# A GRU solved in turns: scan and step of h in two halves of the rows, and the sums over them in halves

## The chip, the core and the metric

The kernel runs on one core of a Trainium2 chip. Its time is the device time of one execution in microseconds (us), as the median of several. The engines of the core named here are TensorE (PE in the profile; its weight loads are PEld), VectorE (DVE), ScalarE (ACT), GpSimd (POOL) and SyncE (SP, which issues DMAs).

## What is computed

The input x has 2 streams of 2048 steps and 512 features. A mixture of experts is added to it, and then a GRU runs over time in each stream, 2048 steps from a state of zero; its states are added to x. The change touches the GRU alone:

```
def step(h, xs):
    xzt, xrt, xht = xs
    z = jax.nn.sigmoid(xzt + h @ U_z + vz)
    r = jax.nn.sigmoid(xrt + h @ U_r + vr)
    hh = jnp.tanh(xht + r * h @ U + vh)
    h_new = (1.0 - z) * h + z * hh
    return (h_new, h_new)
```

## The kernel before, in words

The mixture of experts and the products of the input with the GRU's input weights (the "shares") come first. The function `gru` then works without a step-by-step loop over time. It takes a chunk of 128 steps of both streams (b = 0, 1) at once, 16 chunks in all, and solves it by turns 0 to 6: with the states of the turn before, the gates of all 128 steps are computed as matrix products, and with these gates one scan along time gives new states. Chunk 0 is written out; chunks 1 to 15 are one hardware loop, so in them the values that semaphore waits compare with depend on the loop's counter.

Data lie feature-major: 512 features are KD = 4 rows of 128 partitions, each row with its 128 steps (in keep, gain and the states 130 columns, ROW, the outer two at the chunk's borders). One scan over [128, 4 x 130] does all four rows in one instruction, as the border columns reset it.

In turns 0 to 2 the sums are made anew: ScalarE or TensorE seeds a PSUM bank with the share, and TensorE adds 16 products of 128x128x128 (`add`, called by `total`), over 4 output blocks m and 4 input rows k. From turn 4 on (EXACT = 3, FINE = 3 turns) a sum isn't made anew: only the product with the **step** of h, new state less the one before, is added to the bank. So in turns 4, 5 and 6 TensorE waits in `total` for `h_step_done` and multiplies `h_step(b, k)` (L1388).

For each stream VectorE does, in turns 3 to 5: gain = z * candidate (L1698), the scan (L1633), the step of h (L1709), each waiting for the one before by a semaphore. Ahead of the step lies also `free(k + 1)`, a wait on ScalarE's squares of the steps of the chunk before. In turns 4 and 5, whose reset gate is new (RESETS), VectorE starts with `reset_states` for both streams: a product r * h (L1665), and its step (L1668), for which C's sum waits. For turn 6 `reset_states` is one product of r and the step of h (L1673), done for a stream right behind its step. In turn 6 two copies of the border column (L1705) follow the scan.

The order on TensorE is written out in `turn`. In turn 4: R and Z of stream 0, a low part of stream 1 (16 products with u_lo), R of stream 1, another low part, C of stream 0, Z and C of stream 1. In turn 5 the same without low parts. In turn 6: Z and C of stream 0, Z of stream 1, a seed, C of stream 1, more seeds for turn 0. ScalarE turns each sum into a gate: reset (L1543), z and keep (L1551, L1552), candidate (L1557), and in between squares the steps (L1534) for the check of convergence.

Of the kernel before, what the change touches and what calls it, by code (L numbers as in the profile page):

```python
# [5 lines left out]
ALU = mybir.AluOpType  # L6
# [10 lines left out]
KD = D // P  # L17
# [23 lines left out]
FINE = TURNS - 1 - EXACT  # L41
RESETS = (1, 3, 4, 5)
LOW = 2048.0
R, Z, C = range(3)
ROW = CH + 2
CHECKS = FINE + 1
# [1240 lines left out]
def gru(nc, g, out):  # L1287
# [4 lines left out]
    with ExitStack() as ctx:  # L1292
# [45 lines left out]

        resets = lambda c, k: c * len(RESETS) + sum(t <= k for t in RESETS)

        def all_chunks(eng, turn):

            for k in range(TURNS):
                turn(0, k, False)
            with eng.Fori(0, CHUNKS - 1) as c:
                for k in range(TURNS):
                    turn(c + 1, k, True)

        with nc.Block() as block:
            @block.sync  # L1350
            def _(sp):
                for b in streams:
                    sp.sem_inc(y_done[b], 1)
                    sp.sem_inc(y_stored[b], 16)
                    sp.dma_start(share_in[b][:], shares[b * CHUNKS]).then_inc(share_loaded[b], 16)

                sp.wait_ge(g.stored, 3 * 16 * (TILES + 1))
                sp.wait_ge(g.guess_stored, GUESS_STORES * 16 * TILES)
                with sp.Fori(0, CHUNKS // PER_TILE) as i, sp.Fori(0, PER_TILE) as q:
                    c = i * PER_TILE + q  # L1360

                    after_c = (c + 1) % CHUNKS
                    for b in streams:
                        sp.wait_ge(y_done[b], c + 1)
                        sp.dma_start(x_add[b][:], g.x1_t[b * (TILES // B) + i]
                                     [:, :, bass.ds(q * CH, CH)]).then_inc(x_add_loaded[b], 16)
                    for b in streams:
                        sp.wait_ge(h_done[b], TURNS * c + 1)
# [12 lines left out]

            @block.tensor
            def _(pe):
                def add(to, weights, columns):

                    for m in range(KD):
                        for k in range(KD):
# [13 lines left out]
                def turn(c, k, followed):  # L1401
# [15 lines left out]
                    def total(b, gate, done):  # L1417
                        if first:
                            pe.wait_ge(first_seeded[b], (Z, C).index(gate) + 1)
                        if k == EXACT:  # L1420
                            pe.wait_ge(seeded[b], 3 * c + (R, Z, C).index(gate) + 1)
                        if gate == C:
                            if k == 0:
                                pe.wait_ge(guess_loaded[b], 2 * 16 * (c + 1))
                            elif k <= EXACT:
                                pe.wait_ge(rh_done[b], c * EXACT + k)
                            else:
                                pe.wait_ge(rh_step_done[b], c * FINE + k - EXACT)
                            step = guess_rh[b][:] if k == 0 else rh16[b][:] if k <= EXACT else rh_step(b, k)
                        elif k == 0:  # L1430
                            pe.wait_ge(guess_loaded[b], 2 * 16 * (c + 1))
                            step = guess[b][:]
                        elif k <= EXACT:
                            pe.wait_ge(h_done[b], n)
                            step = before(h16[b])
                        else:
                            pe.wait_ge(h_step_done[b], c * FINE + k - EXACT)
                            step = h_step(b, k)
# [184 lines left out]
            def _(dve):  # L1623
# [6 lines left out]
                def scan(to, keep, gain):  # L1630

                    flat = lambda t: t[:].rearrange("p k t -> p (k t)")
# [16 lines left out]
                def turn(c, k, followed):  # L1649
# [7 lines left out]
                    def reset_states(b, k):  # L1657
                        if k in RESETS:
                            dve.wait_ge(r_done[b], resets(c, k))
                        if k <= EXACT:  # L1660
                            dve.wait_ge(h_done[b], c * TURNS + k)
                            nc.vector.tensor_tensor(rh16[b][:], r16[b][:], before(h16[b]), ALU.mult
                                                    ).then_inc(rh_done[b], 1)
                        elif k in RESETS:
# [4 lines left out]
                                                    rh16[b][:] if k == EXACT + 1 else product(b, k - 1)[:],  # L1669
                                                    ALU.subtract).then_inc(rh_step_done[b], 1)  # L1670
                        else:
                            dve.wait_ge(h_step_done[b], c * FINE + k - EXACT)
# [10 lines left out]
                    for b in streams:  # L1683
# [13 lines left out]
                        else:  # L1697
                            nc.vector.tensor_tensor(after(gain[b]), z[b][:], cand[b][:], ALU.mult  # L1698
                                                    ).then_inc(gain_done[b], 1)
                            dve.wait_ge(gain_done[b], n + 1)  # L1700
                            scan(state(b, k), keep[b], gain[b]).then_inc(h_done[b], 1)
                            dve.wait_ge(h_done[b], n + 1)
                            if k == TURNS - 1:
                                for to in (gain16, gain):
                                    nc.vector.tensor_copy(to[b][:, :, 0:1], state(b, k)[:, :, CH:CH + 1]  # L1705
                                                          ).then_inc(begun[b], 1)
                            else:
                                free(k + 1)
                                nc.vector.tensor_tensor(h_step(b, k + 1), before(state(b, k)),  # L1709
                                                        before(h16[b] if k == EXACT else state(b, k - 1)), ALU.subtract  # L1710
                                                        ).then_inc(h_step_done[b], 1)
                        if k + 1 < TURNS and k + 1 not in RESETS:
                            reset_states(b, k + 1)

# [285 lines left out]
```

## Time and profile before

| what | value |
|---|---|
| median of 3 runs | 2073.39 us (2072.81 to 2074.5) |
| the profiled execution | 2070.41 us, of it the span of the profile 2068.6 us |
| mean granted TensorE clock | 0.979 |
| TensorE busy | 1873.7 us, 91% of the span |
| VectorE busy | 1229.2 us, 59% |
| ScalarE busy | 963.4 us, 47% |
| L1633, the scans | 224 instructions, 278.1 us |
| L1388 over the steps, TensorE | 4096 products, 254.8 us, idle before them 76.5 us |

The GRU stage fills the last 40% of the span, from about 1250 us. Busy time is a sum over a stage; which engine sets the time must be read from the order of the instructions. In the timeline an instruction's line has its start and duration, its engine and line, what it writes and reads, and in brackets the idle time of its engine before it with what ended it. Equal neighbours of one engine are merged ("x32").

### The profile page before, as it was taken

Reading aid. Unit: us, or ns where it says so; the run is one execution under the profiler, and the core shown is the slowest. Engines: PE = TensorE matmul, PEld = TensorE weight load, DVE = VectorE, ACT = ScalarE, POOL = GpSimd, SP = SyncE. Lnnn points to the kernel's source line nnn. Section 1 sums busy time; section 2 is a strip of 40 time slices with the busy share of each in tenths; the row PEclk is TensorE's granted clock in tenths of the full one; section 3 lists DMA queues with packets and bytes.
Section 4 is the critical chain, followed back from the end, with each engine's and each line's share of the span. In section 5 each row is a group of like instructions: output and inputs, shape, how many; then the busy total and the mean of one; then the engine's idle time right before and its main releaser. Section 6 shows DMA issues by size and latency. Waiting matters only on the chain. (4 is left out here: it accounts for less than half of the span.)

```text
span 2068.6 us, 41662 instructions
## 1 busy us (share of the span) xinstructions
PE 1873.7 (91%) x16645; PEld 1590.8 (77%) x16645; DVE 1229.2 (59%) x2034; ACT 963.4 (47%) x1639; POOL 189.7 (9%) x243
## 2 busy tenths in 40 slices
PE   6899999999998999968998988888888888888886
PEld 5688888888877888836776767888888888888785
DVE  5562333323336555544555546888888888888887
ACT  5410111101115555532354245777777777777776
POOL 0037400000000111141221100000000000000000
PEclk9999999999999999989999999999999999999999
DMA  7487611011125444446675643111111111111112
GB/s 275 186 323 260 237 41 41 5 36 41 41 65 190 153 152 153 136 172 237 217 246 185 210 166 103 63 61 61 61 61 61 61 61 61 61 61 61 61 61 71
DMA packets 144135, 248.08 MB, mean 120 GB/s; under 512 B 43110, under 2 KB 80486, under 8 KB 138171
## 3 DMA queue, kind: packets, MB, share of 16 engines
q1 hardware_dynamic: 125578, 186.46, 26.8%
q0 software_dynamic: 18480, 60.57, 8.2%
q8 instruction: 52, 0.85, 0.2%
q14 instruction: 25, 0.20, 0.0%
HBM read 131.91 MB, written 115.08 MB: 119 GB/s over the span
## 5 line engine op out<-in xcount | busy, mean ns | idle before, releaser
L1388 PE MATMUL gate_b<-steps,u_hi 128*128 128x128 f16 x4096 | 254.8, 219 | 76.5 <-DVE steps L1709 72.3
L1388 PEld LDWEIGHTS gate_b<-steps,u_hi 128*128 128x128 f16 x4096 | 230.4, 98 | 96.5 <-DVE steps L1709 85.6
L1633 DVE TENSOR_TENSOR_SCAN h_b<-keep_b,gain_b 128x520 f32<-128x520 f32 (+1 forms) x224 | 278.1, 1242 | 15.5 <-DVE gain_b L1690 3.0
L621 DVE TENSOR_TENSOR work<-work,sh_factor 128x512 f32<-128x512 f32 x64 | 44.0, 688 | 347.1 <-PE sh_factor L417 327.1
L468 ACT ACTIVATE work<-sh_up 128x512 f32<-128x512 f32 x64 | 38.3, 598 | 445.1 <-PE sh_up L417 445.1
L1388 PE MATMUL gate_b<-h_b,u_hi 128*128 128x128 f16 x2560 | 166.5, 219 | 13.9 <-DVE h_b L1633 11.0
L1388 PEld LDWEIGHTS gate_b<-h_b,u_hi 128*128 128x128 f16 x2560 | 147.2, 97 | 35.8 <-DVE h_b L1633 32.8
L1085 PE MATMUL in_bank<-in_x_lo,w_hi 128*128 128x512 f32 x384 | 152.9, 398 | 0.0
L1129 ACT ACTIVATE shares_kept<-in_bank,gate_bias 128x512 f32<-128x512 f32 x48 | 32.9, 685 | 189.7 <-PE in_bank L1086 175.7
L922 DVE TENSOR_TENSOR hidden_parts<-rt_x_turn,hidden_parts 128x512 fp32r<-128x512 f32 x71 | 49.1, 692 | 102.1 <-ACT hidden_parts L879 102.1
L1551 ACT ACTIVATE x_cols<-gate_b 128x512 f32<-128x512 f32 x128 | 76.5, 597 | 68.6 <-PE gate_b L1388 68.6
L1265 DVE TENSOR_SCALAR shares_kept<-in_bank,gate_bias 128x512 f32<-128x512 f32 x48 | 35.9, 749 | 117.5 <-PE in_bank L1086 117.5
L1388 PE MATMUL gate_b<-rh_b,u_hi 128*128 128x128 f16 x1536 | 101.8, 219 | 0.0
L415 PE MATMUL sh_up<-shared_parts 128*128 128x512 f32 x256 | 99.7, 389 | 0.9 <-PEq L140 0.9
L415 PE MATMUL sh_out<-hidden_parts,shared_parts 128*128 128x512 f32 x256 | 99.7, 389 | 0.0
L417 PE MATMUL sh_up<-shared_parts 128*128 128x512 f32 x256 | 99.6, 389 | 0.0
L416 PE MATMUL sh_up<-shared_parts 128*128 128x512 f32 x256 | 99.6, 389 | 0.0
L417 PE MATMUL sh_out<-hidden_parts,shared_parts 128*128 128x512 f32 x256 | 99.6, 389 | 0.0
L415 PE MATMUL sh_factor<-shared_parts 128*128 128x512 f32 x256 | 99.6, 389 | 0.0
L416 PE MATMUL sh_factor<-shared_parts 128*128 128x512 f32 x256 | 99.6, 389 | 0.0
L417 PE MATMUL sh_factor<-shared_parts 128*128 128x512 f32 x256 | 99.6, 389 | 0.0
L416 PE MATMUL sh_out<-hidden_parts,shared_parts 128*128 128x512 f32 x256 | 99.6, 389 | 0.0
(257 smaller groups left out, 4367.1 us busy)
## 6 DMA issues: line engine op xcount, KB each, us to landing
share_in_b<-input_shares SPq DMA_DIRECT2D x34, 768.0 KB, 6.9
input_shares<-shares_kept SPq DMA_DIRECT2D x24, 1024.0 KB, 4.5
x_sorted<-work SPq DMA_DIRECT2D x1, 18432.0 KB, 48.0
x_cols<-x_sorted SPq DMA_DIRECT2D x71, 256.0 KB, 2.6
routed_rows<-x_cols POOLq DMA_DIRECT2D x71, 256.0 KB, 2.4
work<-in_x_dram SPq DMA_DIRECT2D x8, 1024.0 KB, 5.8
work<-in_x_dram POOLq DMA_DIRECT2D x32, 256.0 KB, 3.1
shared_t<-x_cols SPq DMA_DIRECT2D x8, 1024.0 KB, 5.3
```

What stands on the lines that cost most here:

```text
L415: nc.tensor.matmul(to, a_hi, b_hi, start=begin and k == 0, stop=False)
L416: nc.tensor.matmul(to, a_hi, b_lo, start=False, stop=False)
L417: ins = nc.tensor.matmul(to, a_lo, b_hi, start=False, stop=end and k == len(slots) - 1)
L468: nc.scalar.activation(bent[j % 2], up[j % 2][:], ACT.Silu).then_inc(bent_done, 1)
L621: nc.vector.tensor_tensor(hidden[j % 2], bent[j % 2], factor[j % 2][:], ALU.mult).then_inc(hid_step, 1)
L922: nc.vector.tensor_tensor(x_lo[n % 2], x_turn[n % 2][:], x_hi[n % 2].bitcast(F32), ALU.subtract).then_inc(x_split, 1)
L1085: nc.tensor.matmul(to, g.w_hi[:, c, k, cut], x_lo[q][:, k, :], start=False, stop=False)
L1129: nc.scalar.activation(shares[:, :, c, m, :], bank[n % banks][:], ACT.Identity, bias=g.gate_bias[:, c, m, b:b + 1]).then_inc(kept_a, 1)
L1265: nc.vector.tensor_scalar(shares[:, :, c, m, :], bank[n % banks][:], g.gate_bias[:, c, m, b:b + 1], None, ALU.add).then_inc(kept_v, 1)
L1388: ins = nc.tensor.matmul(to[:, m, :], weights[:, k, m * P:(m + 1) * P], columns[:, k, :], start=False, stop=m == KD - 1 and k == KD - 1, s ...
L1551: nc.scalar.activation(z[b][:], bank[b][Z][:], ACT.Sigmoid)
L1633: return nc.vector.tensor_tensor_scan(flat(to), flat(keep), flat(gain), 0.0, ALU.mult, ALU.add)
```

## The change

In turns 3 to 5 the scan and the step of h are done for rows 0 and 1 of the four and then for rows 2 and 3: scan, step, scan, step. Each of the four instructions has half of the elements. `h_done` rises twice in these turns and `h_step_done` twice for each step, so the values waited for are counted anew (`scans`, HALVES). The wait of `free` goes ahead of the first scan. TensorE's sums over the step (R and Z in turns 4 and 5, Z in turn 6) are multiplied in two passes over the four output blocks: the 8 products of input rows 0 and 1 after the first half is done, those of rows 2 and 3 after the second. The sum of C isn't split; nor are turns 0 to 2 and the scan of turn 6.

```
--- before.py
+++ after.py
@@ -41,6 +41,8 @@
 FINE = TURNS - 1 - EXACT
 RESETS = (1, 3, 4, 5)
 LOW = 2048.0
+SCANS = TURNS + FINE
+HALVES = 2
 R, Z, C = range(3)
 ROW = CH + 2
 CHECKS = FINE + 1
@@ -1338,6 +1340,9 @@
 
         resets = lambda c, k: c * len(RESETS) + sum(t <= k for t in RESETS)
 
+
+        scans = lambda c, k: c * SCANS + k + 1 + (HALVES - 1) * min(max(k - EXACT + 1, 0), FINE)
+
         def all_chunks(eng, turn):
 
             for k in range(TURNS):
@@ -1365,7 +1370,7 @@
                         sp.dma_start(x_add[b][:], g.x1_t[b * (TILES // B) + i]
                                      [:, :, bass.ds(q * CH, CH)]).then_inc(x_add_loaded[b], 16)
                     for b in streams:
-                        sp.wait_ge(h_done[b], TURNS * c + 1)
+                        sp.wait_ge(h_done[b], SCANS * c + 1)
                         sp.dma_start(guess[b][:], guesses[b * CHUNKS + after_c]).then_inc(guess_loaded[b], 16)
                         sp.dma_start(guess_rh[b][:], guesses_rh[b * CHUNKS + after_c]).then_inc(guess_loaded[b], 16)
                     for b in streams:
@@ -1381,10 +1386,10 @@
 
             @block.tensor
             def _(pe):
-                def add(to, weights, columns):
+                def add(to, weights, columns, rows=range(KD)):
 
                     for m in range(KD):
-                        for k in range(KD):
+                        for k in rows:
                             ins = nc.tensor.matmul(to[:, m, :], weights[:, k, m * P:(m + 1) * P], columns[:, k, :],
                                                    start=False, stop=m == KD - 1 and k == KD - 1,
                                                    skip_group_check=True)
@@ -1431,11 +1436,15 @@
                             pe.wait_ge(guess_loaded[b], 2 * 16 * (c + 1))
                             step = guess[b][:]
                         elif k <= EXACT:
-                            pe.wait_ge(h_done[b], n)
+                            pe.wait_ge(h_done[b], scans(c, k - 1))
                             step = before(h16[b])
                         else:
-                            pe.wait_ge(h_step_done[b], c * FINE + k - EXACT)
-                            step = h_step(b, k)
+
+                            pe.wait_ge(h_step_done[b], HALVES * (c * FINE + k - EXACT - 1) + 1)
+                            add(bank[b][gate], g.u_hi[:, gate], h_step(b, k), range(KD // HALVES))
+                            pe.wait_ge(h_step_done[b], HALVES * (c * FINE + k - EXACT))
+                            add(bank[b][gate], g.u_hi[:, gate], h_step(b, k), range(KD // HALVES, KD)).then_inc(done[b], 1)
+                            return
                         add(bank[b][gate], g.u_hi[:, gate], step).then_inc(done[b], 1)
 
                     def low(b, gate, turns):
@@ -1627,9 +1636,9 @@
                         nc.vector.memset(t[b][:, :, 0:ROW:ROW - 1], 0.0).then_inc(cleared, 1)
                 dve.wait_ge(cleared, 4 * B)
 
-                def scan(to, keep, gain):
-
-                    flat = lambda t: t[:].rearrange("p k t -> p (k t)")
+                def scan(to, keep, gain, rows=slice(0, KD)):
+
+                    flat = lambda t: t[:, rows].rearrange("p k t -> p (k t)")
                     return nc.vector.tensor_tensor_scan(flat(to), flat(keep), flat(gain), 0.0, ALU.mult, ALU.add)
 
                 def changed(count):
@@ -1658,7 +1667,7 @@
                         if k in RESETS:
                             dve.wait_ge(r_done[b], resets(c, k))
                         if k <= EXACT:
-                            dve.wait_ge(h_done[b], c * TURNS + k)
+                            dve.wait_ge(h_done[b], scans(c, k - 1))
                             nc.vector.tensor_tensor(rh16[b][:], r16[b][:], before(h16[b]), ALU.mult
                                                     ).then_inc(rh_done[b], 1)
                         elif k in RESETS:
@@ -1669,7 +1678,7 @@
                                                     rh16[b][:] if k == EXACT + 1 else product(b, k - 1)[:],
                                                     ALU.subtract).then_inc(rh_step_done[b], 1)
                         else:
-                            dve.wait_ge(h_step_done[b], c * FINE + k - EXACT)
+                            dve.wait_ge(h_step_done[b], HALVES * (c * FINE + k - EXACT))
                             nc.vector.tensor_tensor(rh_step(b, k), r[b][:], h_step(b, k), ALU.mult
                                                     ).then_inc(rh_step_done[b], 1)
 
@@ -1698,17 +1707,21 @@
                             nc.vector.tensor_tensor(after(gain[b]), z[b][:], cand[b][:], ALU.mult
                                                     ).then_inc(gain_done[b], 1)
                             dve.wait_ge(gain_done[b], n + 1)
-                            scan(state(b, k), keep[b], gain[b]).then_inc(h_done[b], 1)
-                            dve.wait_ge(h_done[b], n + 1)
                             if k == TURNS - 1:
+                                scan(state(b, k), keep[b], gain[b]).then_inc(h_done[b], 1)
+                                dve.wait_ge(h_done[b], scans(c, k))
                                 for to in (gain16, gain):
                                     nc.vector.tensor_copy(to[b][:, :, 0:1], state(b, k)[:, :, CH:CH + 1]
                                                           ).then_inc(begun[b], 1)
                             else:
                                 free(k + 1)
-                                nc.vector.tensor_tensor(h_step(b, k + 1), before(state(b, k)),
-                                                        before(h16[b] if k == EXACT else state(b, k - 1)), ALU.subtract
-                                                        ).then_inc(h_step_done[b], 1)
+                                for half, rows in enumerate((slice(0, KD // HALVES), slice(KD // HALVES, KD))):
+
+                                    scan(state(b, k), keep[b], gain[b], rows).then_inc(h_done[b], 1)
+                                    dve.wait_ge(h_done[b], scans(c, k) - HALVES + half + 1)
+                                    nc.vector.tensor_tensor(h_step(b, k + 1)[:, rows], before(state(b, k))[:, rows],
+                                                            before(h16[b] if k == EXACT else state(b, k - 1))[:, rows],
+                                                            ALU.subtract).then_inc(h_step_done[b], 1)
                         if k + 1 < TURNS and k + 1 not in RESETS:
                             reset_states(b, k + 1)
```

## Rows read from the trace of the kernel before

**Rows 1.** Busy time by engine, granted clock, DMA share, GB/s, over the GRU stage.

```profile
1244.00:2068.60 824.60, 718.66 (x11105) 652.70 (x11105) 677.34 (x1038) 591.14 (x1030) 0.00 (x0) 0.99 0.19 64
```

**Rows 2.** Groups of VectorE's instructions in the GRU stage: count, busy us, mean ns, idle.

```profile
L1633 DVE TENSOR_TENSOR_SCAN h_b<-keep_b,gain_b 128x520 f32<-128x520 f32 x128 | 158.9, 1241 | 4.4
...
L1709 DVE TENSOR_TENSOR steps<-h_b 128x512 f16<-128x512 f32 x96 | 66.5, 692 | 7.4
...
L1705 DVE CAST gain_b<-h_b 128x4 f16<-128x4 f32 x32 | 5.6, 176 | 1.1
```

**Rows 3.** Waits in the GRU stage: us in total, times, longest us.

```profile
PE gate_b L1388 <- DVE steps L1709: 72.3, 78, 1.6
```

**Rows 4.** Timeline, turns 3 to 4 of a chunk: start us, us, instruction, idle before.

```profile
1723.87 1.24 DVE L1633 TENSOR_TENSOR_SCAN h_b<-keep_b,gain_b 128x520 f32<-128x520 f32 x1
...
1725.25 0.69 DVE L1709 TENSOR_TENSOR steps<-h_b 128x512 f16<-128x512 f32 x1
...
1725.86 0.68 DVE L1698 TENSOR_TENSOR gain_b<-x_cols 128x512 f32<-128x512 f32 x1
...
1726.00 1.96 PE L1388 MATMUL gate_b<-steps,u_hi 128*128 128x128 f16 x32 [0.41 <-DVE steps L1709]
...
1726.57 1.24 DVE L1633 TENSOR_TENSOR_SCAN h_b<-keep_b,gain_b 128x520 f32<-128x520 f32 x1
...
1727.85 0.69 DVE L1709 TENSOR_TENSOR steps<-h_b 128x512 f16<-128x512 f32 x1
...
1728.46 0.69 DVE L1665 TENSOR_TENSOR rh_b<-x_cols,h_b 128x512 f32<-128x512 f32 x1
...
1728.69 1.06 PE L1388 MATMUL gate_b<-steps,u_hi 128*128 128x128 f16 x16
...
1729.78 0.60 ACT L1543 ACTIVATE x_cols<-gate_b 128x512 f32<-128x512 f32 x1 [0.70 <-PE gate_b L1388]
...
1730.28 1.90 ACT L1534 ACTIVATE area<-steps 128x2048 f16<-128x2048 f16 x1
...
1732.79 0.69 DVE L1698 TENSOR_TENSOR gain_b<-x_cols 128x512 f32<-128x512 f32 x1 [0.96 <-ACT x_cols L1557]
```

**Rows 5.** Timeline, turns 4 to 5 of the same chunk.

```profile
1739.56 2.95 PE L1388 MATMUL gate_b<-steps,u_hi 128*128 128x128 f16 x48 [0.26 <-DVE steps L1668]
...
1740.66 0.60 ACT L1557 ACTIVATE x_cols<-gate_b 128x512 f32<-128x512 f32 x1 [0.73 <-PE gate_b L1388]
...
1740.69 0.69 DVE L1668 TENSOR_TENSOR steps<-rh_b 128x512 f16<-128x512 f32 x1
...
1741.30 0.69 DVE L1698 TENSOR_TENSOR gain_b<-x_cols 128x512 f32<-128x512 f32 x1
```

**Rows 6.** Timeline, turns 5 to 6 of the same chunk.

```profile
1746.72 0.69 DVE L1709 TENSOR_TENSOR steps<-h_b 128x512 f16<-128x512 f32 x1
...
1748.05 0.69 DVE L1698 TENSOR_TENSOR gain_b<-x_cols 128x512 f32<-128x512 f32 x1
...
1748.34 0.48 PE L1413 MATMUL gate_b<-share_in_b,ident_r 128*128 128x512 f32 x1
...
1748.66 1.07 PE L1388 MATMUL gate_b<-steps,u_hi 128*128 128x128 f16 x16
```

**Rows 7.** Timeline, turn 0 of this chunk (1702.91) and of the next.

```profile
1702.91 0.43 DVE L1690 TENSOR_TENSOR gain_b<-z_b,cand_b 128x512 f16<-128x512 f16 x1 [0.33 <-ACT cand_b L1557]
...
1752.81 0.30 DVE L1686 TENSOR_SCALAR keep_b<-z_b 128x512 f16<-128x512 f16 x1 [0.16 <-issue]
...
1753.44 0.43 DVE L1690 TENSOR_TENSOR gain_b<-z_b,cand_b 128x512 f16<-128x512 f16 x1 [0.33 <-ACT cand_b L1557]
```

**Rows 8.** Timeline of VectorE, turn 3 of chunk 0.

```profile
1270.08 1.24 DVE L1633 TENSOR_TENSOR_SCAN h_b<-keep_b,gain_b 128x520 f32<-128x520 f32 x1
1271.35 0.69 DVE L1709 TENSOR_TENSOR steps<-h_b 128x512 f16<-128x512 f32 x1
```

More of the change, by code:

```diff
@@ L43 @@
 LOW = 2048.0
+SCANS = TURNS + FINE
+HALVES = 2
 R, Z, C = range(3)
@@ L1339, in gru @@
         resets = lambda c, k: c * len(RESETS) + sum(t <= k for t in RESETS)
+        scans = lambda c, k: c * SCANS + k + 1 + (HALVES - 1) * min(max(k - EXACT + 1, 0), FINE)
         def all_chunks(eng, turn):
@@ L1367, in _ @@
                     for b in streams:
-                        sp.wait_ge(h_done[b], TURNS * c + 1)
+                        sp.wait_ge(h_done[b], SCANS * c + 1)
                         sp.dma_start(guess[b][:], guesses[b * CHUNKS + after_c]).then_inc(guess_loaded[b], 16)
@@ L1383, in _, with add @@
             def _(pe):
-                def add(to, weights, columns):
+                def add(to, weights, columns, rows=range(KD)):
                     for m in range(KD):
-                        for k in range(KD):
+                        for k in rows:
                             ins = nc.tensor.matmul(to[:, m, :], weights[:, k, m * P:(m + 1) * P], columns[:, k, :],
@@ L1433, in total @@
                         elif k <= EXACT:
-                            pe.wait_ge(h_done[b], n)
+                            pe.wait_ge(h_done[b], scans(c, k - 1))
                             step = before(h16[b])
                         else:
-                            pe.wait_ge(h_step_done[b], c * FINE + k - EXACT)
-                            step = h_step(b, k)
+                            pe.wait_ge(h_step_done[b], HALVES * (c * FINE + k - EXACT - 1) + 1)
+                            add(bank[b][gate], g.u_hi[:, gate], h_step(b, k), range(KD // HALVES))
+                            pe.wait_ge(h_step_done[b], HALVES * (c * FINE + k - EXACT))
+                            add(bank[b][gate], g.u_hi[:, gate], h_step(b, k), range(KD // HALVES, KD)).then_inc(done[b], 1)
+                            return
                         add(bank[b][gate], g.u_hi[:, gate], step).then_inc(done[b], 1)
@@ L1628, in _, with scan @@
                 dve.wait_ge(cleared, 4 * B)
-                def scan(to, keep, gain):
-                    flat = lambda t: t[:].rearrange("p k t -> p (k t)")
+                def scan(to, keep, gain, rows=slice(0, KD)):
+                    flat = lambda t: t[:, rows].rearrange("p k t -> p (k t)")
                     return nc.vector.tensor_tensor_scan(flat(to), flat(keep), flat(gain), 0.0, ALU.mult, ALU.add)
@@ L1660, in reset_states @@
                         if k <= EXACT:
-                            dve.wait_ge(h_done[b], c * TURNS + k)
+                            dve.wait_ge(h_done[b], scans(c, k - 1))
                             nc.vector.tensor_tensor(rh16[b][:], r16[b][:], before(h16[b]), ALU.mult
@@ L1700, in turn @@
                             dve.wait_ge(gain_done[b], n + 1)
-                            scan(state(b, k), keep[b], gain[b]).then_inc(h_done[b], 1)
-                            dve.wait_ge(h_done[b], n + 1)
                             if k == TURNS - 1:
+                                scan(state(b, k), keep[b], gain[b]).then_inc(h_done[b], 1)
+                                dve.wait_ge(h_done[b], scans(c, k))
                                 for to in (gain16, gain):
@@ L1708, in turn @@
                                 free(k + 1)
-                                nc.vector.tensor_tensor(h_step(b, k + 1), before(state(b, k)),
-                                                        before(h16[b] if k == EXACT else state(b, k - 1)), ALU.subtract
-                                                        ).then_inc(h_step_done[b], 1)
+                                for half, rows in enumerate((slice(0, KD // HALVES), slice(KD // HALVES, KD))):
+                                    scan(state(b, k), keep[b], gain[b], rows).then_inc(h_done[b], 1)
+                                    dve.wait_ge(h_done[b], scans(c, k) - HALVES + half + 1)
+                                    nc.vector.tensor_tensor(h_step(b, k + 1)[:, rows], before(state(b, k))[:, rows],
+                                                            before(h16[b] if k == EXACT else state(b, k - 1))[:, rows],
+                                                            ALU.subtract).then_inc(h_step_done[b], 1)
                         if k + 1 < TURNS and k + 1 not in RESETS:
```

2 lines of the change are left out of this document (1 added, 1 removed).

## The prediction, made before the result was known

> **What bounds the kernel now.** I read the table of busy time over the GRU stage first. It lasts some 820 us of the 2068.6 us span, TensorE and VectorE are busy 719 and 677 us of it, and the granted clock is 0.99, the level of 2.4 GHz [rows 1]: neither engine is idle enough to call the other free, so the answer lies in the order of single instructions. The view of the waits then gives the idle time that the change aims at: TensorE waits 72.3 us in 78 waits for the step of h (L1709), of about 1 us each [rows 3]. It is no price yet: an engine that waits for a busy engine gains nothing unless that one ends earlier. So I went through one chunk in order of time (1700 to 1755 us; equal instructions of two chunks lie 50.53 us apart [rows 7]), and asked at each turn what VectorE's next gain (L1698) waits for.
>
> In turn 3 VectorE runs gain, scan and step for stream 0, then for stream 1, with no idle time between them [rows 4]. In turn 4 it does the same, then the two reset products; the gain that opens turn 5 at 1741.30 follows them with no idle time, and the candidate that it also needs ends at 1741.26, so two chains meet there [rows 5]. Through turns 5 and 6 VectorE doesn't idle [rows 6]. Only ahead of turn 0 has it slack: the gain at 1753.44 waited 0.33 us [rows 7]. **VectorE bounds turns 4 to 6**, and TensorE's long waits there are its shadow.
>
> **Cost of the halves on VectorE.** Every duration has a part that doesn't shrink with the length. A conversion of 4 elements takes 176 ns, a step of 512 takes 692, a scan of 520 takes 1241 [rows 2]. With about 160 ns fixed, the step costs (692-160)/512 = 1.04 ns an element and the scan (1241-160)/520 = 2.08, just twice that, which speaks for 160 in both. A half scan is then 160+541 = 0.70 us, a half step 160+266 = 0.43. The gaps come from the timeline: an instruction that needs no result starts 0.08 us before its predecessor ends (step 1725.25 + 0.69 = 1725.94, next gain at 1725.86); one that waits for the result starts 0.04 after it (1726.57 + 1.24 = 1727.81, step at 1727.85) [rows 4].
>
> The new order from the start of scan A to the start of what follows step B, where scan B waits for nothing: 0.70 + 0.04 + 0.43 - 0.08 + 0.70 + 0.04 + 0.43 - 0.08 = 2.18 us. Before it was 1.99 for stream 0 (1723.87 to 1725.86) and 1.89 for stream 1 (1726.57 to 1728.46) [rows 4]. The 0.10 of difference is the wait on the squares: behind stream 0's scan the gap is 0.14, behind stream 1's 0.04, and in chunk 0, which hasn't that wait, stream 0's is 0.03 too (1271.32 to 1271.35) [rows 4, 8]. I read it as the time to form a new wait value after a wait that blocked. The change moves this wait between gain and scan, where it also follows a blocking wait: I keep the 0.09. The squares themselves are long done. So stream 0 takes 2.27 instead of 1.99, stream 1 2.18 instead of 1.89: **+0.29 us each, +0.57 to 0.58 a turn** (0.48 if the wait's value becomes free). The other new wait values are formed while a half scan runs, so I cost them at nothing; without that cover each costs about 0.09.
>
> One rule speaks against such a split. The Trainium skill, page "VectorE: DVE Perf Modes", section "The TRN2 errata — SBUF-src ops pay a fixed extra latency per instruction", advises tiles of 512 elements or more, as each instruction pays a fixed latency. Its table has 58 cycles for that, its text about 150. By 58 a half step would be 327 ns and the split nearly free; by 151 it is 424 ns. The row with 4 elements takes 176 ns, which 58 cycles (60 ns) can't explain, so the trace sides with the larger.
>
> **What TensorE gets.** Sixteen multiplications take 1.06 us and the next sixteen only 0.90 more (32 in 1.96) [rows 4], so eight go in 0.45, and from the start of the second eight to their end is 0.62. The first eight now run before step B ends; a gate's sum is ready 0.05 + 0.62 after step B instead of 0.05 + 1.07 after the whole step: 0.45 earlier relative to VectorE's end, which is itself 0.29 (stream 0) or 0.57 (stream 1) later. I add both along each chain.
>
> *Turn 3 to 4.* VectorE's stream 1 chain: step B ends 0.57 later, at 1729.11 instead of 1728.54. R of stream 1 started at 1728.69, behind a low part of 16, not at 1728.59 [rows 4]. Now TensorE has R and Z of stream 0 done earlier, does its first half and starts the second at 1729.16, ends at 1729.78 instead of 1729.75. The reset gate, the square of the steps (1730.28), the candidate and gain follow on ScalarE [rows 4]: turn 4's gain starts **+0.03**.
>
> *Turn 4 to 5.* R of stream 1 is again about neutral. But C of stream 0 waits for both products of stream 0's reset, which VectorE runs behind stream 1's step: it starts 0.60 late (0.03 + 0.57), from 1739.56 to 1740.16, and this sum isn't multiplied in halves. Its candidate ends 1741.86 instead of 1741.26 [rows 5]; the gain of turn 5 starts **+0.61**, up to 0.02 less for the slack between the two chains.
>
> *Turns 5 and 6.* VectorE without slack: turn 6's gain at 1748.05 becomes **+1.19** [rows 6].
>
> *Turn 6 to 0.* Here the early half counts. Z of stream 1 starts its second half 0.05 after step B: 1747.41 + 1.19 + 0.05 = 1748.65, lasts 0.45 to the next start, a seed takes 0.32 (1748.34 to 1748.66), so C starts at 1749.42 instead of 1748.66 [rows 6]: +0.76. Turn 0 is TensorE's: its candidate comes +0.76. VectorE reaches keep at 1752.81 + 1.19 = 1754.00, and gain 0.22 behind (0.30 long, less the overlap of 0.08) at 1754.22 instead of 1753.44 [rows 7]: **+0.78**. All of turns 0 to 2 hangs on that gain's scan and moves with it.
>
> TensorE's added wait in the middle of 160 sums (10 a chunk) has multiplications of the second half and nothing else behind it. No row shows its price between two sums that are ready; from below nothing, from above the gap of 0.09 as on VectorE, and it would lie mostly where TensorE waits anyway. I take nothing. SyncE's wait on h is still for the first turn's scan; only its number changes. No transfer is added.
>
> **The sum**: 15 chunks x 0.78 = 11.7, and 1.19 in the last, whose turn 6 isn't followed by a turn 0: +12.9 us. The profiled execution took 2070.4 us (span 2068.6) and would take 2083.3; the median of the runs is 3.0 above it, at 2073.4, so I forecast **2086.3 us** there, +0.6%.
>
> **Rivals.**
> *A. The half instructions cost half.* If 160 ns were not paid twice (0.62 and 0.35 a half), scan to next would be 1.95 and 1.86, 0.07 less a turn than now. Then step B no longer holds R of stream 1 in turn 4: TensorE comes to its second half at 1728.65 and ends at 1729.27, 0.48 early, and turn 4 opens at -0.48; turn 5 opens at -0.57 (another 0.07, and 0.02 of slack), turn 6 at -0.64, and C in turn 6 starts at 1747.6, -1.05, which gain in turn 0 can follow: 15 x 1.05 + 0.64 = 16.4 us faster, **2057**. Between this and my case the time is about linear in the added length; it turns at +0.15 us a stream and turn, half of my 0.29. For it: waits of 72.3 us to be filled. Against: the row of 176 ns. 1 in 10.
> *B. Gain and price cancel* (about +0.15): **2073**, with 160 ns partly hidden under the neighbour. Against: the 0.08 overlap is already in my sum. 8 in 100. It is also the case where the first half starts early and does nothing for the end.
> *C. Waits cost more.* If one more new value per stream and turn isn't covered, +0.38 instead of +0.29: turn 4 opens at +0.21, turn 5 at +0.95, turn 6 at +1.71, turn 0 at +1.30: 15 x 1.30 + 1.71 = +21.2, **2094.6**. For it: the gap of 0.14, and 6 waits where there were 3. Against: a half scan of 0.70 covers a value of 0.09. 14 in 100. The Trainium skill, page "VectorE: DVE Perf Modes", section "The DRAIN you can't avoid", says that the next instruction doesn't start before the pipe is empty; scan B would then start 0.08 later and the time be near this rival's. Here the next one starts 0.08 us before the end [rows 4], so I don't weigh it higher.
>
> **How the numbers follow.** My case 0.68, A 0.10, B 0.08, C 0.14. With the squares' wait free in my case (0.48 a turn: turn 0 at +0.47) the sum is +7.9, 2081.3. The range must hold that and rival C's time, and leaves out A, part of B and the end of C: 2076 to 2096. Faster by over 0.2% is A, 0.10; within 0.2% (4 us, about what a measurement of this kernel can tell from no change) is B, 0.08; slower 0.82.
>
> **What would show it.** Half scans of 0.70 us and half steps of 0.43 (wrong if 0.62 and 0.35: then A). Scan A to the next stream's gain 2.2 to 2.3 us. VectorE's busy time up by 96 x (0.16 + 0.17) = 31 us. A chunk of 51.3 us instead of 50.5. C of stream 0 in turn 5 later by 0.6 relative to the turn's gain; TensorE's waits for the step in twice as many pieces, its idle time larger by 0.8 a chunk, not smaller. If chunks shrink, some chain that I hold bound by VectorE's end was bound by the start of a sum; if the time rises past 2096, the waits cost what I left out.

## The result, and the profile after

The changed kernel takes 2082.36 us (median of 5 runs, 2080.28 to 2084.56), the kernel before 2072.94 us in the same series: ratio 1.004, 95% interval [1.0029, 1.0051], 9.4 us slower. The forecast was +12.9 us.

The times of whole runs of one kernel scatter by 2 to 7 us, and in the profiles the GRU stage starts anywhere from 1249 to 1254 us. So I also measure the stage alone: from its first gain to the end of its last `change`. Before that is 1249.55 to 2058.31, 808.8 us; after, 1251.69 to 2069.93, 818.2 us: **+9.5 us in this stage, as much as the medians differ by**.

The first view is that of VectorE's groups in the GRU stage of the changed kernel, shapes apart (count, busy us, mean ns, idle before). It answers to [rows 2]:

```profile
L1642 DVE TENSOR_TENSOR_SCAN h_b<-keep_b,gain_b 128x260 f32<-128x260 f32 x192 | 133.7, 696 | 7.3
...
L1722 DVE TENSOR_TENSOR steps<-h_b 128x256 f16<-128x256 f32 x192 | 81.6, 425 | 6.6
...
L1642 DVE TENSOR_TENSOR_SCAN h_b<-keep_b,gain_b 128x520 f32<-128x520 f32 x32 | 39.7, 1242 | 1.1
```

A half scan takes 696 ns, not 621, and a half step 425, not 346: the fixed part of some 150 to 160 ns is paid twice. Two halves cost 1392 and 850 ns where one piece cost 1241 and 692.

The timeline of VectorE in turn 3 of one chunk after, to set beside [rows 4] and the gain that opens turn 3 before:

```profile
1723.16 0.68 DVE L1698 TENSOR_TENSOR gain_b<-x_cols 128x512 f32<-128x512 f32 x1
```

After:

```profile
1730.42 0.69 DVE L1707 TENSOR_TENSOR gain_b<-x_cols 128x512 f32<-128x512 f32 x1
1731.24 0.70 DVE L1642 TENSOR_TENSOR_SCAN h_b<-keep_b,gain_b 128x260 f32<-128x260 f32 x1
1731.97 0.42 DVE L1722 TENSOR_TENSOR steps<-h_b 128x256 f16<-128x256 f32 x1
1732.31 0.69 DVE L1642 TENSOR_TENSOR_SCAN h_b<-keep_b,gain_b 128x260 f32<-128x260 f32 x1
1733.04 0.43 DVE L1722 TENSOR_TENSOR steps<-h_b 128x256 f16<-128x256 f32 x1
1733.38 0.69 DVE L1707 TENSOR_TENSOR gain_b<-x_cols 128x512 f32<-128x512 f32 x1
1734.11 0.70 DVE L1642 TENSOR_TENSOR_SCAN h_b<-keep_b,gain_b 128x260 f32<-128x260 f32 x1
...
1736.25 0.69 DVE L1674 TENSOR_TENSOR rh_b<-x_cols,h_b 128x512 f32<-128x512 f32 x1
```

From a gain's start to the next instruction after its step it is 2.96 us for stream 0 (1730.42 to 1733.38) and 2.87 for stream 1 (to 1736.25), against 2.70 (1723.16 to 1725.86) and 2.60 (1725.86 to 1728.46) before: +0.26 and +0.27. Between stream 0's gain and its first half scan lie 0.13 us (1731.11 to 1731.24), where stream 1 has 0.04: the gap that stood behind the scan before has moved with the wait on the squares.

Turn 4 all the same opens on time. TensorE's sum R of stream 1 and the reset gate that ScalarE makes of it, in the same chunk after:

```profile
1735.77 1.24 PE L1393 MATMUL gate_b<-steps,u_hi 128*128 128x128 f16 x16
...
1737.05 0.60 ACT L1552 ACTIVATE x_cols<-gate_b 128x512 f32<-128x512 f32 x1 [0.89 <-PE gate_b L1393]
```

The reset gate starts 6.63 us after turn 3's gain (1730.42 to 1737.05), before it was 6.62 (1723.16 to 1729.78), and from there to turn 4's gain it is 3.01 us in both.

The timeline of the same chunk's turn 4 to 5 and 6 to 0, beside [rows 5 to 7]:

```profile
1740.06 0.69 DVE L1707 TENSOR_TENSOR gain_b<-x_cols 128x512 f32<-128x512 f32 x1 [0.96 <-ACT x_cols L1566]
...
1746.02 0.62 PE L1393 MATMUL gate_b<-steps,u_hi 128*128 128x128 f16 x8 [0.45 <-DVE steps L1722]
...
1747.35 2.85 PE L1393 MATMUL gate_b<-steps,u_hi 128*128 128x128 f16 x48 [0.70 <-DVE steps L1677]
...
1749.08 0.69 DVE L1707 TENSOR_TENSOR gain_b<-x_cols 128x512 f32<-128x512 f32 x1 [0.35 <-ACT x_cols L1566]
...
1755.77 0.62 PE L1393 MATMUL gate_b<-steps,u_hi 128*128 128x128 f16 x8 [0.45 <-DVE steps L1722]
...
1756.36 0.68 DVE L1707 TENSOR_TENSOR gain_b<-x_cols 128x512 f32<-128x512 f32 x1
...
1761.03 0.30 DVE L1695 TENSOR_SCALAR keep_b<-z_b 128x512 f16<-128x512 f16 x1 [0.29 <-issue]
1761.30 0.43 DVE L1699 TENSOR_TENSOR gain_b<-z_b,cand_b 128x512 f16<-128x512 f16 x1
```

C of stream 0 in turn 5 starts 7.29 us after turn 4's gain (1740.06 to 1747.35), before it was 6.77 (1732.79 to 1739.56): +0.52, and the gain of turn 5 now stands idle for 0.35 us until the candidate made from it. In turn 6 the second eight products of Z of stream 1 need 0.62 us (1755.77) instead of 1.07, and that gives part of the loss back.

The waits of the stage, in us in total, times and longest. Before, for the step of r * h:

```profile
PE gate_b L1388 <- DVE steps L1668: 4.2, 16, 0.3
```

After:

```profile
PE gate_b L1393 <- DVE steps L1722: 60.5, 125, 0.9
...
PE gate_b L1393 <- DVE steps L1677: 11.3, 16, 0.7
```

TensorE waits less for the step of h than in [rows 3] (60.5 us against 72.3), in more and shorter pieces, and more for the products of the reset (11.3 against 4.2). **The time rose while the wait that the halves shorten fell by 12 us.**

Below, every kernel is read by the same rule: the time from the first gain (stream 0) of turn 3, 4, 5, 6 to that of the next turn, and of turn 6 to turn 0, in one chunk near 1720 to 1765 us. The rest of a chunk, turns 0 to 2, takes 20.25 us in the kernel before (1702.91 to 1723.16).

| kernel | 3 to 4 | 4 to 5 | 5 to 6 | 6 to 0 | sum, on before | stage, on before | ratio of times, interval |
|---|---|---|---|---|---|---|---|
| before | 9.63 | 8.51 | 6.75 | 5.39 | | 808.8 us | |
| changed | 9.64 | 9.02 | 7.28 | 4.94 | +0.60 | +9.5 | 1.004 [1.0029, 1.0051] |
| whole_sums | 10.07 | 9.03 | 7.26 | 5.38 | +1.46 | +23.5 | 1.0111 [1.0096, 1.0127] |
| two_passes | 9.62 | 8.51 | 6.75 | 5.38 | -0.02 | -0.5 | 1.0001 [0.9992, 1.001] |
| turn3_only | 9.63 | 8.51 | 6.74 | 5.39 | -0.01 | 0.0 | 0.9993 [0.9984, 1.0002] |
| turn4_only | 9.63 | 9.02 | 6.76 | 5.38 | +0.51 | +7.7 | 1.0031 [1.002, 1.0042] |
| turn5_only | 9.63 | 8.51 | 7.28 | 4.93 | +0.07 | +1.6 | 1.0007 [0.9998, 1.0016] |
| step_halves | 9.37 | 8.64 | 6.89 | 5.05 | -0.33 | -5.0 | 0.9977 [0.9967, 0.9987] |
| step_35 | 9.37 | 8.51 | 6.89 | 5.05 | -0.46 | -6.3 | 0.9967 [0.9955, 0.9979] |
| early_wait | 9.54 | 8.42 | 6.66 | 5.38 | -0.28 | -2.7 | 0.9973 [0.9961, 0.9985] |
| after_early | 9.53 | 8.94 | 7.19 | 4.94 | +0.32 | +5.5 | 1.0025 [1.0015, 1.0035] |
| step_best | 9.36 | 8.52 | 6.82 | 5.05 | -0.53 | -6.9 | 0.9966 [0.9952, 0.9979] |
| step_best_early | 9.27 | 8.42 | 6.73 | 5.04 | -0.82 | -11.2 | 0.9932 [0.9919, 0.9946] |

The sum times 15 chunks and the stage agree within 1.1 us, but for two. In whole_sums it is 15 x 1.46 = 21.9 against 23.5, as the last chunk adds its own 1.5. In early_wait it is 15 x 0.28 = 4.2 against 2.7. In that profile chunk 0 took 0.4 us longer than in the kernel before, two later chunks took longer too (50.44 and 51.14 us instead of 50.25), and TensorE waited 1.6 us for a share's transfer, from its view of the waits:

```profile
PE gate_b L1423 <- DMA share_in_b<-input_shares: 1.6, 2, 1.3
```

The kernel before has one such wait, of 0.5 us. SyncE issues this transfer some 8 us before TensorE's first seed needs it (1740.26 to 1748.34 in the kernel before); a single late one moves the stage by about 1 us. Each stage time is that of one profiled execution, and the first turn of chunk 0, which is alike in all the kernels, differs by up to 0.7 us between them: differences of the stage below 1 us say nothing by themselves, those of the turns, which repeat in every chunk, do.

### The profile page after: what moved, and what is told of

It reads as the page before. It is cut to its first block and busy times, and to the rows that moved or that the text cites. A ratio compares the mean times of both kernels' runs of the same rounds, so it can differ in the third digit from the quotient of the medians.

```text
span 2080.6 us, 42109 instructions
## 1 busy us (share of the span) xinstructions
PE 1890.2 (91%) x16645; PEld 1594.8 (77%) x16645; DVE 1251.6 (60%) x2226; ACT 964.9 (46%) x1639; POOL 190.1 (9%) x243
## 5 line engine op out<-in xcount | busy, mean ns | idle before, releaser
L1393 PE MATMUL gate_b<-steps,u_hi 128*128 128x128 f16 x4096 | 271.9, 219 | 73.8 <-DVE steps L1722 60.5
L1642 DVE TENSOR_TENSOR_SCAN h_b<-keep_b,gain_b 128x260 f32<-128x260 f32 (+2 forms) x320 | 292.6, 914 | 19.5 <-DVE gain_b L1699 3.0
L1707 DVE TENSOR_TENSOR gain_b<-x_cols 128x512 f32<-128x512 f32 x128 | 87.9, 687 | 21.1 <-ACT x_cols L1566 21.1
L417 PE MATMUL sh_out<-hidden_parts,shared_parts 128*128 128x512 f32 x256 | 99.7, 389 | 0.0
L419 PE MATMUL sh_out<-hidden_parts,shared_parts 128*128 128x512 f32 x256 | 99.6, 389 | 0.0
```

What stands on the lines that cost most here:

```text
L417: nc.tensor.matmul(to, a_hi, b_hi, start=begin and k == 0, stop=False)
L419: ins = nc.tensor.matmul(to, a_lo, b_hi, start=False, stop=end and k == len(slots) - 1)
```

## The experiments

Each kernel was timed in turns with the kernel before on the same chip. The edits are shown against the changed kernel or the one before, shortened. The semaphores' counts follow from a table HOW of what is done whole, what with the step alone in halves ('step') and what with scan and step in halves ('both').

**Which engine pays? whole_sums** takes the early half from TensorE and leaves VectorE's halves:

```
-    pe.wait_ge(h_step_done[b], HALVES * (c * FINE + k - EXACT - 1) + 1)
-    add(bank[b][gate], g.u_hi[:, gate], h_step(b, k), range(KD // HALVES))
     pe.wait_ge(h_step_done[b], HALVES * (c * FINE + k - EXACT))
-    add(..., h_step(b, k), range(KD // HALVES, KD)).then_inc(done[b], 1)
+    add(..., h_step(b, k), range(KD)).then_inc(done[b], 1)
```

> VectorE as in the changed kernel (scan and step in halves in turns 3 to 5), but TensorE multiplies a whole sum after both halves. Theory 1 (VectorE pays the fixed part of each instruction twice, and TensorE's early half gives part of it back): each turn opens later by what the early half had hidden. Turn 4 opens 0.43 us later than in the kernel before, turn 5 0.96, turn 6 1.5, and the next chunk 1.5 (the changed kernel: 0.01, 0.52, 1.05, 0.60). 15 x 1.5 + 1.3 = +24 us on the kernel before, ratio about 1.011. Theory 2 (TensorE's two passes with a wait between them are the cost, VectorE's halves are hidden): back to the kernel before, ratio 1.000.

Measured: ratio 1.0111, the stage +23.5 us. The turns open 0.44, 0.96 and 1.47 us late, and turn 0 1.46: VectorE's cost with nothing given back. The row that shows the give-back missing is the sum Z of stream 1 in turn 6, from the timeline of this kernel:

```profile
1761.53 1.07 PE L1398 MATMUL gate_b<-steps,u_hi 128*128 128x128 f16 x16 [1.63 <-DVE steps L1725]
1762.12 0.68 DVE L1714 TENSOR_TENSOR gain_b<-x_cols 128x512 f32<-128x512 f32 x1
```

All sixteen products start after the second half (1.07 us), where the changed kernel has only eight left then (0.62). The early half is worth 23.5 - 9.5 = **14.0 us** in this change; the added instructions cost 23.5.

**two_passes** is the other side alone: whole scan and step, TensorE in two passes with two waits.

```
 nc.vector.tensor_tensor(h_step(b, k + 1), ...)         # one piece, as before
-pe.wait_ge(h_step_done[b], c * FINE + k - EXACT)
-add(bank[b][gate], g.u_hi[:, gate], step).then_inc(done[b], 1)
+for rows in (range(0, 2), range(2, 4)):
+    pe.wait_ge(h_step_done[b], c * FINE + k - EXACT)
+    add(bank[b][gate], g.u_hi[:, gate], step, rows)    # the last one then_inc
```

> VectorE as before the change (whole scan, whole step), but TensorE multiplies the sums over the step in two passes, with two waits for the same value. Theory 1: nothing on the path, within 1 us of the kernel before, ratio 1.000. Theory 2 (the passes and waits on TensorE cost): about +9 us, ratio 1.004.

Measured: 1.0001 [0.9992, 1.001], every turn within 0.01 us of before. The second pass and the 160 added waits of TensorE cost nothing that can be seen, as I had taken. Theory 2 falls with both runs.

**In which turn?** The change in one turn only:

```
+# by turn and stream; turn3_only, and turn4_only and turn5_only alike
+HOW = {(3, 0): 'both', (3, 1): 'both', (4, 0): 'whole', (4, 1): 'whole', (5, 0): 'whole', (5, 1): 'whole'}
 ...
+if how == 'both':      # scan, step, scan, step over half of the rows each
 ...
+else:                  # whole scan, then the step
```

> The change in turn 3 alone. Theory 1 (each chain for itself): turn 4 opens at +0.01 us, as R of stream 1 ends at the same time, and nothing behind it moves: 0 to +0.5 us, ratio 1.000. Rival (the cost is VectorE's added work, wherever it lies): a third of the changed kernel's 9.4 us, +3.1 us, ratio 1.0015.

> The change in turn 4 alone. Theory 1: C of stream 0 in turn 5 waits for products of the reset that VectorE does behind stream 1's step, so turn 5 opens 0.5 us later and all behind it moves: 16 x 0.51 = +8 us, ratio 1.004, nearly all that the change costs. Rival (added work, wherever it lies): +3.1 us, ratio 1.0015.

> The change in turn 5 alone. Theory 1: VectorE opens turn 6 0.53 us later, but Z of stream 1 in turn 6 has its first half multiplied by then and C behind it starts 0.45 earlier relative to that, so turn 0 opens at +0.1: 15 x 0.1 + 0.3 = +1.8 us, ratio 1.001. Without the give-back it would be +8 us, ratio 1.004. By a third of the added work: +3.1, ratio 1.0015.

Measured: 0.0, +7.7 and +1.6 us of stage, together 9.3 where the whole change costs 9.5. The three turns add the same instructions (each 32 more scans and 32 more steps), and their prices differ: nothing, 7.7 and 1.6 us. The rival "a third each" (3.1) is out. Turn 3's row shows why it is free. Turn 3 and 4 of turn3_only:

```profile
1726.88 0.68 DVE L1714 TENSOR_TENSOR gain_b<-x_cols 128x512 f32<-128x512 f32 x1
...
1729.84 0.68 DVE L1714 TENSOR_TENSOR gain_b<-x_cols 128x512 f32<-128x512 f32 x1
...
1736.51 0.69 DVE L1714 TENSOR_TENSOR gain_b<-x_cols 128x512 f32<-128x512 f32 x1 [0.96 <-ACT x_cols L1573]
```

Stream 0's part takes 2.96 us instead of 2.70, and still turn 4 opens after 9.63, with the same 0.96 of idle time: what opens it is R of stream 1, ready 0.45 sooner after a step that ends 0.53 later, behind a queue that had 0.1 to give. Turn 4's halves come out in full: C of stream 0 isn't in halves, and the product of the reset that it waits for stands on VectorE behind the step of stream 1. No run moves that product or splits C. The gains that open turns 4 and 5 in turn4_only:

```profile
1740.84 0.69 DVE L1714 TENSOR_TENSOR gain_b<-x_cols 128x512 f32<-128x512 f32 x1 [0.96 <-ACT x_cols L1573]
...
1749.86 0.69 DVE L1714 TENSOR_TENSOR gain_b<-x_cols 128x512 f32<-128x512 f32 x1 [0.36 <-ACT x_cols L1573]
```

From one to the next it is 9.02 us, 0.36 of it idle for the candidate, where [rows 5] have none. In turn 5 the halves cost 0.53 (5 to 6) and give back 0.46 (6 to 0).

**The early half for a smaller price.** Only the step is cut; the scan stays whole:

```
 scan(state(b, k), keep[b], gain[b]).then_inc(h_done[b], 1)
 dve.wait_ge(h_done[b], ...)
 free(k + 1)
-nc.vector.tensor_tensor(h_step(b, k + 1), ...).then_inc(h_step_done[b], 1)
+for rows in (slice(0, 2), slice(2, 4)):
+    nc.vector.tensor_tensor(h_step(b, k + 1)[:, rows], ...).then_inc(h_step_done[b], 1)
```

step_halves does it in turns 3 to 5, step_35 in 3 and 5.

> The scan stays whole; only the step of h is done in halves, and TensorE multiplies in halves, in turns 3 to 5. VectorE pays one fixed part more a stream and turn (0.34 + 0.34 instead of 0.61 to the next instruction, +0.07 us), a sum is still ready 0.45 us earlier relative to VectorE's end. Theory 1 and its chains: turn 4 opens at -0.25 us (TensorE's own queue holds R of stream 1 then), turn 5 at -0.12, turn 6 at +0.02, turn 0 at -0.41: 15 x -0.41 = -6.1 us, about 2067, ratio 0.997. Rival (the early half is worth nothing, only VectorE's added time counts): 0.14 x 3 a chunk, +5 us, ratio 1.002.

> As with the step alone in halves, but turn 4 left whole, where VectorE's end and not TensorE's sum opens the next turn. Theory 1: turn 4 opens at -0.25, turn 5 at -0.25, turn 6 at -0.11, turn 0 at -0.54: 15 x -0.54 = -8.2 us, about 2065, ratio 0.996. Rival (the early half helps in turn 4 too): slower than with all three turns in halves.

Measured: -5.0 and -6.3 us of stage, ratios 0.9977 [0.9967, 0.9987] and 0.9967 [0.9955, 0.9979]: both faster than before. Turn 4 opened at -0.26 as worked out, turn 6 cost +0.14. Turn 6 to 0 gave 0.34, not the 0.43 expected. The timeline of step_35 in turns 5 and 6:

```profile
1747.11 0.76 DVE L1725 TENSOR_TENSOR steps<-h_b 128x256 f16<-128x256 f32 x2
...
1747.59 1.07 PE L1398 MATMUL gate_b<-steps,u_hi 128*128 128x128 f16 x16 [1.27 <-DVE steps L1725]
...
1748.46 0.47 PE L1423 MATMUL gate_b<-share_in_b,ident_r 128*128 128x512 f32 x1
...
1748.78 1.07 PE L1398 MATMUL gate_b<-steps,u_hi 128*128 128x128 f16 x16
```

The second half of the step ends 0.34 us after the first, but eight products take 0.45: TensorE goes through all sixteen without a wait, and the gain is the 0.34 by which the first half is earlier. I had worked from the second half's end.

**The wait on the squares.** early_wait is the kernel before with `free` ahead of the wait on the candidate; after_early is the changed kernel with the same:

```
+if EXACT <= k < TURNS - 1:
+    free(k + 1)
 dve.wait_ge(cand_done[b], n + 1)
 ...
 dve.wait_ge(h_done[b], ...)
-free(k + 1)
```

> The kernel before, with the wait on the squares moved ahead of the wait on the candidate, so that it no longer follows a wait that blocked. If the 0.10 us behind stream 0's scan is the time to form its value: the gap falls from 0.14 to 0.04, turns 5 and 6 each open 0.09 earlier and with them the next chunk, 15 x 0.18 = -2.7 us, ratio 0.9987. If it is the time of a further wait as such, whatever its place: the gap moves ahead of the gain and the time stays, ratio 1.000.

> The changed kernel with the wait on the squares ahead of the wait on the candidate. In the change this wait lies between gain and first half scan, where the gap is 0.12 us against 0.04 in stream 1. If its place is worth there what it was worth in the kernel before (0.09 in each of three turns), a chunk gets 0.27 us shorter than in the changed kernel (51.13), which leaves +0.33 on the kernel before: about +5 us, ratio 1.0026, against 1.004 for the change. If the other new values (two waits on h a stream) take its place, the time stays at 1.004.

Measured: each of the three turns is 0.09 shorter in early_wait, and 0.11, 0.08 and 0.09 in after_early (against the changed kernel); stages -2.7 (with the late transfers) and -4.0 us (818.2 to 814.3). The gap is gone. VectorE in turn 5 of the kernel before, then of early_wait:

```profile
1742.02 1.24 DVE L1633 TENSOR_TENSOR_SCAN h_b<-keep_b,gain_b 128x520 f32<-128x520 f32 x1
...
1743.38 0.69 DVE L1709 TENSOR_TENSOR steps<-h_b 128x512 f16<-128x512 f32 x1
```

```profile
1742.13 1.24 DVE L1649 TENSOR_TENSOR_SCAN h_b<-keep_b,gain_b 128x520 f32<-128x520 f32 x1
1743.41 0.69 DVE L1727 TENSOR_TENSOR steps<-h_b 128x512 f16<-128x512 f32 x1
```

Before, 0.12 us lie between the scan's end and the step (1743.26 to 1743.38), in early_wait 0.04 (1743.37 to 1743.41), and no new gap stands ahead of the scan. So the 0.09 isn't a price of a wait as such: it is work that is hidden when it doesn't follow a wait that blocks. What this work is, no run shows. Chunk 0 can't tell, as it leaves this wait out altogether. Stream 1 has the same wait, for the same value, behind its own scan, and only 0.04 there ([rows 4]): that fits a value formed once a turn, but isn't tested. I had expected turn 4 to stay and only turns 5 and 6 to gain, -2.7 us; that the stage came out at just that is luck, three gains less the late transfers and the longer chunk 0. Turn 4 gained too, as TensorE's queue in turn 4 starts with stream 0's step itself ([rows 4], 1726.00, waited 0.41).

**Put together.** step_best halves the step in turn 3 for both streams, in turn 5 for stream 1, and nothing in turn 4; step_best_early also moves the wait.

```
+HOW = {(3, 0): 'step', (3, 1): 'step', (4, 0): 'whole', (4, 1): 'whole', (5, 0): 'whole', (5, 1): 'step'}
```

> The step in halves only where the sum over it opens what follows: in turn 3 for both streams, in turn 5 for stream 1. Turn 4 opens at -0.26 us, turn 5 at -0.26, turn 6 at -0.19 (one fixed part more), turn 0 at -0.53: 15 x -0.53 = -8 us, ratio 0.996, a little under the kernel that also halves stream 0 in turn 5 (0.9967). Rival: Z of stream 0 in turn 6, now whole again, delays C of stream 0 behind it and the gain of turn 6, then it is no faster or slower than that one.

> The same, with the wait on the squares ahead of the wait on the candidate. If both gains add, turn 4 opens at -0.35, turn 5 at -0.44, turn 6 at -0.46, turn 0 at -0.80: 15 x -0.80 = -12 us, ratio 0.994, about 2062: faster than both kernels. If TensorE's queue holds turn 4 once the steps are halved, the first 0.09 is lost and it is -10.7 us, ratio 0.995.

Measured: -0.53 us a chunk for the first (as expected) and -0.82 for the second (expected -0.80), stages -6.9 and -11.2 us, each some 1 us short of what was expected (-8 and -12). **step_best_early is faster than both kernels**: 2061.01 us against 2074.85 before, ratio 0.9932 [0.9919, 0.9946]. The halving of stream 0 in turn 5 bought nothing: without it 5 to 6 is 6.82 instead of 6.89. The interval of step_best (0.9952 to 0.9979) overlaps that of step_35; only the profiles tell them apart. The openings of turns 3, 4, 5, 6 and 0 in step_best_early:

```profile
1720.54 0.68 DVE L1716 TENSOR_TENSOR gain_b<-x_cols 128x512 f32<-128x512 f32 x1
...
1729.81 0.69 DVE L1716 TENSOR_TENSOR gain_b<-x_cols 128x512 f32<-128x512 f32 x1 [0.96 <-ACT x_cols L1573]
...
1738.23 0.69 DVE L1716 TENSOR_TENSOR gain_b<-x_cols 128x512 f32<-128x512 f32 x1
...
1744.96 0.69 DVE L1716 TENSOR_TENSOR gain_b<-x_cols 128x512 f32<-128x512 f32 x1
...
1750.00 0.43 DVE L1708 TENSOR_TENSOR gain_b<-z_b,cand_b 128x512 f16<-128x512 f16 x1 [0.20 <-ACT cand_b L1573]
```

## Why the prediction was right, and where it was off

*Direction and mechanism.* The forecast was slower, because VectorE pays the fixed part twice where it bounds the turns, and TensorE's early half gives only part of it back. whole_sums shows the one, +23.5 us, and the difference to it the other, -14.0; two_passes shows that TensorE's second pass alone costs nothing. The measured 2082.4 lies inside the range, 3.9 us under the forecast of 2086.3.

*Half instructions.* Predicted 0.70 and 0.43; measured 0.696 and 0.425. In the rule that I weighed (the Trainium skill, "VectorE: DVE Perf Modes", "The TRN2 errata — SBUF-src ops pay a fixed extra latency per instruction") the figure of about 150 cycles holds here: the estimate worked out from it is 424 ns, 425 were measured; the estimate by 58 cycles is 327.

*Length a stream and turn.* Predicted +0.29, measured +0.26 and +0.27: this is the term of the sum that was mis-sized. From half scan to half scan I had 0.70 + 0.04 + 0.35 = 1.09; the trace has 1.07 (1731.24 to 1732.31), and as much again to the gain. By turn 6's opening this adds up to most of the 0.14 us by which that was overestimated, out of 0.18 at turn 0: some 2 of the 3.4 us of the miss.

*The openings.* Turn 4: +0.03 predicted, +0.01 measured. Turn 5: +0.61, measured +0.52 (0.01 + 0.51). Turn 6: +1.19, measured +1.05. Turn 0: +0.78, measured +0.60. So 15 x 0.60 and about 0.9 in the last chunk are 9.9, against 9.5 in the stage and 9.4 in the medians; my 12.9 came from 15 x 0.78 + 1.19. A chunk takes 51.1 us, not the 51.3 that I had named as a sign.

*Two steps that were wrong.* I had VectorE run through turn 4 and its reset products without idle time. But in the kernel before it waits for stream 1's reset gate ahead of the second product, and after it doesn't:

```profile
1739.96 0.69 DVE L1665 TENSOR_TENSOR rh_b<-x_cols,h_b 128x512 f32<-128x512 f32 x1 [0.46 <-ACT x_cols L1543]
```

```profile
1747.31 0.69 DVE L1674 TENSOR_TENSOR rh_b<-x_cols,h_b 128x512 f32<-128x512 f32 x1
```

Over the stage this idle time went from 16.0 to 0.5 us. It took up most of what the halves added on VectorE: by that engine alone turn 5 could have opened at 1748.65 (1748.04 + 0.69 - 0.08), 8.59 us after turn 4 instead of 8.51. The other 0.43 of the 0.51 is C of stream 0 and its candidate. So in turn 4 it isn't VectorE's sum of work that sets the time, but the one product that stands behind both streams' steps; the forecast for turn 5 came out near because it followed this chain too.

"Through turns 5 and 6 VectorE doesn't idle" fails in turn 6 of the kernel before: the gain of stream 1 waited for its candidate. It started at 1750.40, 0.11 after the copy in front of it; after, at 1758.50, right on the copy's heels (1758.43). So VectorE took up about 0.2 us there that I hadn't counted, and lost 0.13 again ahead of keep (idle 0.29, before 0.16). Turn 0 is opened by TensorE's chain anyway (its candidate ends 0.03 before the gain at 1761.30), and what that chain gives back came out as worked out: 0.45 (6 to 0: 5.39 to 4.94), predicted 1.19 - 0.76 = 0.43.

*TensorE's idle time.* I had said that it would be larger by 0.8 us a chunk. By the busy time of the products it isn't: in the stage alone TensorE is busy 727.0 us of 818.2, and 714.2 of 808.8 before, idle 91.2 against 94.5. The busy time of products rose by 13 us with no product added: a group of eight is recorded with 0.17 us of tail that sixteen in a row have once. The weight loads, whose busy time stays the same within 1 us (649.3 against 648.4), show it: idle 168.9 against 160.4 us, +8.5, or 0.53 a chunk.

*VectorE's busy time.* I had named +31 us. The durations of scans and steps add up to 255.0 us against 225.4, +29.6; the stage's busy time rose by only 22.2 (676.0 to 698.2), as it counts the 0.08 us by which neighbours overlap once.

*The wait on the squares.* That its 0.09 moves with it was right (0.13 ahead of the scan); after_early shows that it was worth 4.0 us in the changed kernel.

*The rivals.* A (halves cost half) needed 0.62 and 0.35 us. Its idea that the time turns at some added length lives on in step_halves: with +0.07 instead of +0.27 a stream and turn the same early half gains 5 us. My line through the two points gave the turn at +0.15, which between -0.33 (at +0.07) and +0.60 (at +0.265) comes out at 0.14, though the two kernels differ in more than this length. B (gain and price cancel) is what turn 5 alone comes near to (+0.07 us a chunk), not the whole. C (waits cost more) is out: the gaps of the new waits are 0.03 to 0.04.

## What to carry to other kernels

Halving an operation so that the next engine can start sooner pays only if the time it adds is less than what the consumer's head start (here 0.34 to 0.45 us) is worth at the place that opens the next stage; cut only the last short operation, only where its consumer is what is late, and follow each chain separately, as equal work cost nothing in one turn and 7.7 us in another. The time added was 0.07 us a stream and turn for the step in halves and 0.27 for scan and step. A long wait on the profile (72 us) is no measure of it: here it fell by 12 us while the kernel became slower by 9. Put a wait that is long fulfilled ahead of the wait that blocks, not behind it.

## What the runs showed of the hardware that was not expected

A wait that never blocks cost 0.09 us where it stood behind one that did, once a turn: in stream 0 and not in stream 1, which waits for the same value. Moved ahead of the wait for the candidate it cost nothing (0.27 us a chunk in early_wait, 4.0 us of stage in after_early). TensorE's weight loads and products went through 160 added waits without a visible gap (two_passes, 1.0001). The time before the GRU stage varies by almost 5 us between profiles (first gain at 1248.86 in one profile, at 1253.68 in another), so effects of 1 to 2 us could be read only from the stage, not from the runs' times.
